# A mixture-of-experts and low-rank kernel: first unit in float32, loads on two queues, splits and gate steps reordered

### What is the reference?

```
for e in range(E):                      # E = 4, B = 8, L = D = 128, hidden 512
    h = gelu(context_c @ ew1[e] + eb1[e], approximate=True)
    out += w_be[:, e][:, None, None] * mask[e] * (h @ ew2[e] + eb2[e])
shared = gelu(context_c @ sw1 + sb1, approximate=True) @ sw2 + sb2
x = x + out + shared                    # w_be: normalized top 2 of softmax(gate)
c = layernorm(ada_emb) * ln_gamma + ln_beta
w = gelu(c @ W1 + bias1) @ W2 + bias2   # a1, b1, a2, b2: rank 8
mid = gelu(x @ base_down + (x @ a2) @ b2.T)
x = x + x + mid @ base_up.T + a1 @ (b1.T @ mid)
```

### Which lines change?

The first four chunks (WHOLE = 4) multiply the loaded float32 tiles directly, with no h_hi and h_lo, and need neither w_hi nor w_lo. The shared weights' splits, still needed for the second half, are made last instead of first. The first weights go out first on SyncE's queue, the first half of x and cols on ScalarE's. VectorE takes the remainder of weight part 2, ScalarE converts part 3 instead of part 0, and gate steps, weight conversions, adaptive products and merges get other slots. Four of eight warm-up products go, and the condition's hidden product comes behind the first Z. hidden_hi and hidden_lo run from chunk 4 on.

```diff
@@ -58,6 +58,7 @@
     ORDER = (SHARED, 0, 3, 1, 2)
     CHUNKS = HALVES * NE * NC
     LAG = 3
+    WHOLE = NC
     NZ, NH = 3, 5
     HALF_ROWS = HB * R
     STEP = 128 + HB
@@ -232,8 +233,10 @@
         o_copied = sem("o_copied")
 
 
-        ACT_HI = (0, 5, 7, 9)
-        DVE_LO = 1
+        ACT_HI = (3, 5, 7, 9)
+        DVE_HI = (2, 4, 6, 8, 0, 1)
+        DVE_LO = (2,)
+        POOL_LO = (3, 4, 5, 6, 7, 8, 9, 0, 1)
 
         def w_part(tile, k):
             return tile[:, ORDER[k // 2], k % 2, :]
@@ -243,14 +246,14 @@
             if k in ACT_HI:
                 eng.wait_ge(w_hi_act, ACT_HI.index(k) + 1)
             else:
-                eng.wait_ge(w_hi_ok, k - sum(j < k for j in ACT_HI) + 1)
+                eng.wait_ge(w_hi_ok, DVE_HI.index(k) + 1)
 
         def wait_split(eng, k):
 
-            if k < DVE_LO:
-                eng.wait_ge(w_lo_ok, k + 1)
+            if k in DVE_LO:
+                eng.wait_ge(w_lo_ok, DVE_LO.index(k) + 1)
             else:
-                eng.wait_ge(w_lo_pool, k - DVE_LO + 1)
+                eng.wait_ge(w_lo_pool, POOL_LO.index(k) + 1)
 
         def half(hf):
             return slice(hf * HB, (hf + 1) * HB)
@@ -268,13 +271,12 @@
                 e, f = ORDER[k // 2], k % 2
                 sp.dma_start(w[:, e, f, :], w_d[e, :, f * H:(f + 1) * H]).then_inc(w_in[k], 16)
 
+            load_w(0)
             sp.dma_start(rows[:], rows_d).then_inc(rows_in, 16)
-            sp.dma_start(xT[:, half(0), :], xT_d[:, half(0), :]).then_inc(x_in[0], 16)
-            sp.dma_start(cols[:], cols_d).then_inc(cols_in, 16)
-            load_w(0)
             load_w(1)
+            load_w(2)
             sp.dma_start(xT[:, half(1), :], xT_d[:, half(1), :]).then_inc(x_in[1], 16)
-            for k in range(2, 2 * NE):
+            for k in range(3, 2 * NE):
                 load_w(k)
             for c in range(2):
                 rs = slice(c * R // 2, (c + 1) * R // 2)
@@ -323,12 +325,12 @@
                                        br[:, g, xs].unsqueeze(2).broadcast_to([128, HB, n]),
                                        ALU.add).then_inc(xb_ok, 1)
 
-            for k in range(DVE_LO, 5):
+            for k in POOL_LO[:2]:
                 weight_lo(k)
 
             pool.wait_ge(shifted_ok, 1)
             pool.tensor_tensor(lg[:, 2, :], base_e, lg[:, 0, :], ALU.pow).then_inc(exp_ok, 1)
-            for k in range(5, 2 * NE):
+            for k in POOL_LO[2:]:
                 weight_lo(k)
 
             pool.wait_ge(x1_hi, 1)
@@ -363,12 +365,13 @@
                 nc.scalar.activation(w_part(w_hi, k), w_part(w, k), ACT.Copy).then_inc(w_hi_act, 1)
 
 
+            act.dma_start(xT[:, half(0), :], xT_d[:, half(0), :]).then_inc(x_in[0], 16)
+            act.dma_start(cols[:], cols_d).then_inc(cols_in, 16)
             act.wait_ge(consts_ok, 5)
             nc.scalar.activation(table_probe[:], ones[0:1, 0:1], ACT.Gelu).then_inc(probed, 1)
 
             act.wait_ge(x_in[0], 16)
             nc.scalar.activation(x_hi[:, half(0), :], xT[:, half(0), :], ACT.Copy).then_inc(x0_hi, 1)
-            weight_hi(0)
 
             act.wait_ge(cols_in, 16)
             act.wait_ge(hpre_ok, 1)
@@ -379,8 +382,10 @@
                 lo, hi = SPAN[e]
                 n = HB * (hi - lo)
                 act.wait_ge(z_ok, i + 1)
-                if i >= NH:
-                    act.wait_ge(lo_ok, i - NH + 1)
+                if WHOLE <= i - NH:
+                    act.wait_ge(lo_ok, i - NH - WHOLE + 1)
+                elif i >= NH:
+                    act.wait_ge(y_ok, i - NH + 1)
                 b = EB1 + e * NC + c
                 nc.scalar.activation(h[:, i % NH, 0:n], Z[i % NZ][:, 0:n], ACT.Gelu_apprx_tanh,
                                      bias=cols[:, b:b + 1]).then_inc(h_ok, 1)
@@ -396,13 +401,11 @@
 
 
 
-            weight_at = {3: 5, 6: 7, 8: 9}
-            gelu(0)
-            hidden_hi(0)
-            gelu(1)
-            for i in range(2, CHUNKS - 1):
+            weight_at = {1: 3, 4: 5, 7: 7, 9: 9}
+            for i in range(CHUNKS - 1):
                 gelu(i)
-                hidden_hi(i - 1)
+                if i > WHOLE:
+                    hidden_hi(i - 1)
                 if i in weight_at:
                     weight_hi(weight_at[i])
             hidden_hi(CHUNKS - 2)
@@ -435,7 +438,7 @@
                 hf, e, c, _ = unit(i)
                 lo, hi = SPAN[e]
                 n = hi - lo
-                if c == 0 and i > 0:
+                if c == 0 and i >= WHOLE:
                     wait_split(pe, 2 * ORDER.index(e))
                     pe.wait_ge((x_lo_ok, x1_lo)[hf], 1)
                 if i >= NZ:
@@ -443,35 +446,39 @@
                 o = Z[i % NZ][:, 0:HB * n].rearrange("p (b t) -> p b t", b=HB)
                 xs = half(hf)
                 ws = slice(c * 128, (c + 1) * 128)
-                if i == 0:
-                    pe.wait_ge(x0_hi, 1)
-                    wait_hi(pe, 0)
+                if i < WHOLE:
+                    pe.wait_ge(x_in[0], 16)
+                    pe.wait_ge(w_in[0], 16)
+                    pe.matmul(o, w[:, e, 0, ws], xT[:, xs, lo:hi], start=True, stop=True).then_inc(z_ok, 1)
+                    return
                 pe.matmul(o, w_hi[:, e, 0, ws], x_hi[:, xs, lo:hi], start=True, stop=False)
-                if i == 0:
-                    pe.wait_ge(x_lo_ok, 1)
                 pe.matmul(o, w_hi[:, e, 0, ws], x_lo[:, xs, lo:hi], start=False, stop=False)
-                if i == 0:
-                    wait_split(pe, 0)
                 pe.matmul(o, w_lo[:, e, 0, ws], x_hi[:, xs, lo:hi], start=False, stop=True).then_inc(z_ok, 1)
 
             def y_product(i):
                 _, e, c, u = unit(i)
                 lo, hi = SPAN[e]
                 n = HB * (hi - lo)
+                o = Y[u % 2][:, 0:n]
+                s = i % NH
+                ws = slice(c * 128, (c + 1) * 128)
+                if i < WHOLE:
+                    pe.wait_ge(w_in[1], 16)
+                    pe.wait_ge(h_ok, i + 1)
+                    pe.matmul(o, w[:, e, 1, ws], h[:, s, 0:n], start=(c == 0),
+                              stop=(c == NC - 1)).then_inc(y_ok, 1)
+                    return
                 if c == 0:
                     wait_split(pe, 2 * ORDER.index(e) + 1)
                     if u >= 2:
                         pe.wait_ge(acc_ok, u - 1)
                 if i < CHUNKS - 1:
-                    pe.wait_ge(hi_ok, i + 1)
+                    pe.wait_ge(hi_ok, i - WHOLE + 1)
                 else:
                     pe.wait_ge(last_hi, 1)
-                o = Y[u % 2][:, 0:n]
-                s = i % NH
-                ws = slice(c * 128, (c + 1) * 128)
                 pe.matmul(o, w_hi[:, e, 1, ws], h_hi[:, s, 0:n], start=(c == 0), stop=False)
                 pe.matmul(o, w_lo[:, e, 1, ws], h_hi[:, s, 0:n], start=False, stop=False)
-                pe.wait_ge(lo_ok, i + 1)
+                pe.wait_ge(lo_ok, i - WHOLE + 1)
                 pe.matmul(o, w_hi[:, e, 1, ws], h_lo[:, s, 0:n], start=False, stop=(c == NC - 1)).then_inc(y_ok, 1)
 
             def logits():
@@ -546,18 +553,18 @@
                 mm.then_inc(o_ok, 1)
 
 
-            side = {5: [logits], 11: [spread_weights],
-                    33: [lambda: merge(0)], 34: [lambda: merge(1)], 37: [lambda: merge(2)], 38: [lambda: merge(3)],
+            side = {6: [logits], 11: [spread_weights],
+                    35: [lambda: merge(0)], 36: [lambda: merge(1)], 38: [lambda: merge(2)], 39: [lambda: merge(3)],
                     CHUNKS + 1: [lambda: mid_product(0)]}
             for r in range(R):
-                side[15 + r] = [lambda r=r: adaptive(r, r + 1)]
-            warm_up(6)
+                side[18 + r] = [lambda r=r: adaptive(r, r + 1)]
+            warm_up(4)
             cond_turned()
-            warm_up(2)
-            cond_hidden()
             for i in range(CHUNKS + LAG):
                 if i < CHUNKS:
                     z_product(i)
+                if i == 0:
+                    cond_hidden()
                 for job in side.get(i, []):
                     job()
                 if i >= LAG:
@@ -756,12 +763,14 @@
                 lo, hi = SPAN[e]
                 n = HB * (hi - lo)
                 s = i % NH
+                if i < WHOLE:
+                    return
                 if i == CHUNKS - 1:
                     dve.wait_ge(h_ok, i + 1)
                     nc.vector.tensor_copy(h_hi[:, s, 0:n], h[:, s, 0:n]).then_inc(last_hi, 1)
                     dve.wait_ge(last_hi, 1)
                 else:
-                    dve.wait_ge(hi_ok, i + 1)
+                    dve.wait_ge(hi_ok, i - WHOLE + 1)
                 if i >= NH:
                     dve.wait_ge(y_ok, i - NH + 1)
                 nc.vector.tensor_tensor(h_lo[:, s, 0:n], h[:, s, 0:n], h_hi[:, s, 0:n].bitcast(F32),
@@ -859,22 +868,21 @@
             normed()
             affine_cond()
             x_lo_part(0)
-            weight_lo(0)
-            weight_hi(1)
```

(27 more changed lines are left out.)

### What does the profiler show before the change?

The page is one execution under the profiler, slowest core; times in us unless marked ns, Lnnn a source line. Parts: engine busy times, 40 slices in busy tenths (PEclk is TensorE's granted clock), DMA queues, the critical chain, the costliest instruction groups (busy, mean ns, idle before and its releaser), DMA issues.

```text
span 86.1 us, 1143 instructions
## 1 busy us (share of the span) xinstructions
PE 71.9 (83%) x321; PEld 55.6 (65%) x321; DVE 68.9 (80%) x146; ACT 51.5 (60%) x92; POOL 41.6 (48%) x41
## 2 busy tenths in 40 slices
PE   1988974999506999990999999999995899999970
PEld 1656642678205768880897878878883469669950
DVE  0446999577999988999289998966999998959750
ACT  6239994519910567864255676989898046668230
POOL 7463673669990236069979834500079950000000
PEclk9999999759996599999999999999999999999999
DMA  0869999940000000000000000041000000000033
GB/s 3 262 221 299 377 421 430 419 174 1 0 0 0 0 4 8 0 4 0 0 0 0 0 0 0 0 104 26 0 0 0 0 0 0 0 0 4 0 122 122
DMA packets 3029, 6.45 MB, mean 75 GB/s; under 512 B 392, under 2 KB 912, under 8 KB 2768
## 3 DMA queue, kind: packets, MB, share of 16 engines
q1 hardware_dynamic: 3024, 6.40, 20.8%
HBM read 5.61 MB, written 0.52 MB: 71 GB/s over the span
## 4 chain that ended last, share of the span: by engine, by line
PE 45%; DVE 23%; issue 10%; DMA 6%; POOL 6%; ACT 4%; SPq 2%; DVEq 0%; ACTq 0%
DVE h_lo L767 10%; PE Y L475 7%; PE Y L472 6%; DMA xT<-in_xT 6%; PE Y L473 5%; PE Z L455 4%; PE Z L452 4%; PE Z L449 4%; ACT h_hi L395 4%; POOL W_lo L339 4%; PE S L500 3%; PE S L520 2%; POOL lg L330 2%; PE S L521 2%; PE S L501 2%
## 5 line engine op out<-in xcount | busy, mean ns | idle before, releaser
L385 ACT ACTIVATE h<-Z,cols 128x512 f32<-128x512 f32 (+1 forms) x40 | 25.2, 632 | 25.6 <-PE Z L455 25.3
L767 DVE TENSOR_TENSOR h_lo<-h,h_hi 128x512 fp32r<-128x512 f32 (+1 forms) x40 | 30.7, 767 | 5.7 <-ACT h_hi L395 5.4
L395 ACT ACTIVATE h_hi<-h 128x512 fp32r<-128x512 f32 (+1 forms) x39 | 22.1, 568 | 0.0
L475 PE MATMUL Y<-h_lo,w_hi 128*128 128x512 f32 (+1 forms) x40 | 15.9, 398 | 5.5 <-DVE h_lo L767 5.5
L449 PE MATMUL Z<-x_hi,w_hi 128*128 128x512 f32 (+1 forms) x40 | 15.3, 382 | 1.1 <-POOL w_lo L315 0.6
L339 POOL TENSOR_TENSOR W_lo<-W,W_hi 128x512 fp32r<-128x512 f32 x8 | 13.1, 1656 | 6.3 <-DVE W_hi L595 6.3
L472 PE MATMUL Y<-h_hi,w_hi 128*128 128x512 f32 (+1 forms) x40 | 16.0, 401 | 0.0
L455 PE MATMUL Z<-x_hi,w_lo 128*128 128x512 f32 (+1 forms) x40 | 15.2, 381 | 0.0
L473 PE MATMUL Y<-h_hi,w_lo 128*128 128x512 f32 (+1 forms) x40 | 15.2, 380 | 0.0
L452 PE MATMUL Z<-x_lo,w_hi 128*128 128x512 f32 (+1 forms) x40 | 15.1, 378 | 0.0
L315 POOL TENSOR_TENSOR w_lo<-w,w_hi 128x512 fp32r<-128x512 f32 x9 | 12.1, 1358 | 4.9 <-DVE w_hi L576 4.9
(11 more groups left out here) (112 smaller groups left out, 79.6 us busy)
## 6 DMA issues: line engine op xcount, KB each, us to landing
w<-in_w SPq DMA_DIRECT2D x10, 256.0 KB, 6.3
W<-in_W SPq DMA_DIRECT2D x2, 1024.0 KB, 9.4
xT<-in_xT SPq DMA_DIRECT2D x2, 256.0 KB, 3.9
other<-summand SPq DMA_DIRECT2D x4, 64.0 KB, 2.0
out<-oT SPq DMA_DIRECT2D x1, 256.0 KB, 2.0
out<-oT SPq DMA_DIRECT2D x2, 128.0 KB, 1.7
base<-in_base SPq DMA_DIRECT2D x1, 128.0 KB, 10.2
b<-in_b SPq DMA_DIRECT2D x2, 64.0 KB
```

The lines of the kernel that those rows point to most:

```text
L385: nc.scalar.activation(h[:, i % NH, 0:n], Z[i % NZ][:, 0:n], ACT.Gelu_apprx_tanh, bias=cols[:, b:b + 1]).then_inc(h_ok, 1)
L395: nc.scalar.activation(h_hi[:, i % NH, 0:n], h[:, i % NH, 0:n], ACT.Copy).then_inc(hi_ok, 1)
L475: pe.matmul(o, w_hi[:, e, 1, ws], h_lo[:, s, 0:n], start=False, stop=(c == NC - 1)).then_inc(y_ok, 1)
L767: nc.vector.tensor_tensor(h_lo[:, s, 0:n], h[:, s, 0:n], h_hi[:, s, 0:n].bitcast(F32), ALU.subtract).then_inc(lo_ok, 1)
```

### How fast was the old version?

| | before |
|---|---|
| time, median of 3 (range) | 91.31 us (91.28 to 91.87) |
| span of the profiled execution | 86.1 us (its own time is not listed apart) |
| TensorE busy (PE) | 71.9 us, 83% |
| VectorE busy (DVE) | 68.9 us, 80% |
| ScalarE busy (ACT) | 51.5 us, 60% |
| GpSimd busy (POOL) | 41.6 us, 48% |
| PE idle from 20.0 to 26.5 us | 3.87 us |
| granted TensorE clock, 14 to 20 us | 0.72 |

### What did the forecast say?

The first third was taken as bound by the hand-off of split tiles, not TensorE's work. Gelu -1, early waits -3 to -4, softmax -2 to -3, slow clock -1 to -2, float32 +1.6: about -7, 84.5 us (81.3 to 88.6).

### What happened to the run time?

Run time went up by 3.7%.

The changed kernel takes 95.01 us (median of 4, 94.18 to 97.12) against 91.3 us (median of 4, 90.15 to 91.87): ratio 1.0366, 95% interval 1.0262 to 1.047. Its profiled execution took 94.18 us with a span of 92.4 us at a mean granted TensorE clock of 0.963; the profiled span before was 86.1 us at 0.960.

A forecast was written before the change was run, and what follows sets the result against it.

The forecast's parts named there:

- the first product starts near 4.2 us and gelu near 7: Kernel start: without splits of the first unit's hidden tiles, its products wait for loads and gelu alone; gelu 7 instead of 8.0 (-1).
- the early waits: First unit: TensorE's waits for converted weights and a held-up subtraction, such as 1.28 us at 14.43; to fall about 3 to 4.
- the softmax stall: At L680 the softmax scaling stands behind GpSimd's weight subtractions and TensorE idles 3.97 us; claimed to shrink by 2 to 3 us.
- the lead: Time gained in the first unit; the sum counted no loss of it, only the strongest way to the other side did.
- the slow-clock stretch: The stretch at slow clock after the softmax stall; claimed to shrink, -1 to -2 us.
- The float32 price: First unit's products on TensorE: a chunk's half costs 0.89 us in float32 against 0.69 for three split products, +1.6 us.
- The strongest way to the other side: Stall at L680 returns whole, later stretch absorbs the head start, only the float32 price stays: 92.9 us; slower by over 1%: 0.05.

### Why was the prediction wrong?

Forecast were 84.5 us (81.3 to 88.6), from 91.3; measured were 95.0. The forecast summed what the float32 unit saves and left out what the moves around it cost.

The main cause, by runs: the change is slower through what was moved around the float32 unit, in several parts, and for the most part not through the unit itself. In one run the row inputs went out first again, the shared expert's weight splits came in front, all adaptive and merge slots were put back and TensorE's wait for the gate was taken out (its product reads other data, so the weights are not the gate's; in the kernel before that product does not wait either). Its span was 87.8 us at a granted clock of 0.959, against 92.4 at 0.963 for the change and 86.0 to 86.4 for the kernel before; at 0.942 it was 87.7 and 87.9, against 94.0 at 0.946 and 87.3 to 87.8. So 4.6 to 6.3 us of the loss lie in these four, and up to 1.8 us are left. The parts one by one, in span at about equal clock:

| one edit alone | effect |
|---|---|
| row inputs first again, in the changed kernel | 2.0 to 2.7 us less, at three clocks |
| TensorE without its wait for the gate, in the changed kernel | 2 to 3.5 us less |
| shared weights' splits in front, in the changed kernel | 1.7 to 2.0 us less |
| adaptive and merge slots moved, in the kernel before | 1.8 us more |
| W2's conversions early, in the changed kernel | nothing clear (93.8 to 96.1 against 95.3) |

They overlap: the sum of the first four is 7.5 to 10 us, and the change costs about 6.

The steps of the forecast, one by one (a chunk's place is the start of the last step of its second product on TensorE):

- That the first product starts near 4.2 us and gelu near 7 instead of 8.0 (-1): wrong. They came at 6.88 and 10.87 us. The step took the product to need its own loads alone. On TensorE the turned condition, the layer norm's result transposed, stands ahead of the product, and it needs the 5.6 KB of row inputs, which now go out behind 256 KB of weights and land at 4.90 instead of 2.23 us. With the row inputs first again the product started at 4.63 and gelu at 8.59.
- That the early waits fall by 3 to 4 us and the softmax stall by 2 to 3: right in direction. TensorE's wait behind the stall fell from 3.97 to 2.12 us, by 1.85, and at chunk 7, with the stall behind both, the changed kernel was 4.3 us ahead in spite of its late start. This lead is not one at equal clock: up to there the kernel before had run 6.8 us at half clock and the changed kernel none. The forecast read the softmax scaling as lasting exactly as long as GpSimd's five subtractions; it starts 0.42 us behind them and ends with them (5.81 and 6.21 us). The stall moved: the scaling fell from 5.81 to 0.22 us, while a hidden-half subtraction, 0.67 us elsewhere, took 4.03 beside GpSimd's three weight subtractions. The Trainium skill, "SBUF — State Buffer", section "Who interferes with whom", says that a VectorE instruction with two SBUF inputs contends with a GpSimd instruction that reads SBUF, that the ports the two share are an exclusive lock, and that issue order decides who blocks. The trace agrees in both directions: 4.03 against 0.67 us here, and in the kernel before a GpSimd subtraction of 1.3 us took 3.33 beside VectorE's conversions and hidden-half subtractions of about 0.5 us each.
- That the lead lasts: this is the step that failed, and the sum put its loss at nothing without a reason. In TensorE's row a product of the gate's result stands at chunk 11. The gate's last steps were put behind chunks 8 and 9 on a delayed VectorE, that product kept its slot, and TensorE stood still 4.01 us: the lead was gone at chunk 8. With this wait taken out alone it stood 4.68 us at the first W2 subtraction instead, since GpSimd has the shared weights' splits ahead of W2's and was idle 6.46 us there (8.25 in the changed kernel) for a conversion placed in the slot of chunk 11. W2's subtractions so start 9.8 us later than before, and between chunks 14 and 22 the changed kernel lost another 5.8 us.
- That the slow-clock stretch shrinks (-1 to -2): wrong. The mean granted clock was 0.960 before and 0.963 after, with 6.8 us at half clock in both; it only lies elsewhere, in two stretches up to 29.9 us before, in one from 31.4 to 38.3 us, behind the wait of 4.01 us, after.
- The float32 price, +1.6: right in size, for products at full clock. A float32 product and the split product behind it took 1.09 us from start to next (14.20 to 15.29), less 0.23 that is 0.86 for 512 columns, 0.17 more than three split products, and 1.4 us for eight. The Trainium skill, "FP8 and Floating Point Precision", section "TensorE Precision Notes", says that true float32 makes four passes through the array. An estimate by that page is 4 x 0.23 = 0.92 us, and the trace agrees within 0.06.
- The strongest way to the other side was put at 92.9 us: the stall returns whole, the later stretch takes the head start, only the float32 price stays. The head start was lost, as it says; but the stall came back only in part (2.12 of 3.97 us), and the moved work, which it does not name, made the kernel slower than that.

What is left with the four put back, up to 1.8 us in span, is not shown to be the float32 unit's. That kernel was 4.3 us ahead of the kernel before at chunk 8 and 1.2 us ahead at chunks 22 and 29, all at full clock, while the kernel before had had its slow stretches; then its own 6.8 us at half clock came, from 67.0 to 73.8 us, and chunks 29 to 39 took 18.08 us instead of 15.27. One execution without any half clock had a span of 84.6 us; of the kernel before none is on record. Between chunks 8 and 22 the row of W2's conversions and subtractions ran at about 1.86 us a pair, and its last subtraction started 1.2 us ahead, too. That this row absorbs the lead is read from the trace; no run that takes the row away was made, so it is not shown. Also open is how the four effects divide where they overlap.

### What carries over to other kernels?

Before a head start is counted, follow it through the next instructions of each engine in program order: what waits for another engine's late result there (a small side product, a later subtraction) can give it back in one wait, here 4.01 us. A small input that heads a chain of small steps goes out ahead of the large loads, not behind them (2.0 to 2.7 us here). When work is put off ("the splits are needed only later"), look at what stands behind it on the engine that gets it: here the next user of that engine started 9.8 us later, and putting the work back in front was worth 1.7 to 2.0 us alone. Compare two kernels at equal granted clock, and look where in each the slow stretch lies.

### What did the runs show of the hardware that was not expected?

- Span follows the granted clock within one kernel: the kernel before had 85.5 us at 0.980, 86.0 to 86.4 at 0.960, 88.8 to 90.2 at 0.920 to 0.924. That spread, over 5%, is larger than the measured effect of the change.
- What a stretch at half clock costs depends on where it lies. With the four parts put back the span was 84.6 us in an execution at 1.000 and 87.8 us in one with 6.8 us at half clock from 67.0 us on, 3.2 us more. The kernel before lost 0.5 to 0.9 us from 0.980 (85.5) to 0.960, where its trace has 6.8 us at half clock before and behind the softmax stall.
- VectorE's subtraction did not get in between three GpSimd subtractions in a row (4.03 us beside 3.74 us) and ended 0.56 us behind the last of them. Two subtractions at 26.03 us took 3.37 us instead of 2.5, and there VectorE's steps did get in.
- The first float32 product took 1.87 us (6.88 to 8.75, when the next product on TensorE starts), about twice the 0.86 us of later ones, and TensorE's weight loads took 0.29 to 0.34 us up to the one at 10.03 us, against 0.19 from 11.6 us on, while the granted clock of the stretch from 3 to 9 us is given as 1.00. TensorE had stood idle 2.88 us just before it, up to the turned condition, after four warm-up products. With the row inputs first again that idle time is 0.22 us and the first product's records still last 2.04 us, against 2.08 with the change, so the idle time alone does not explain it.
